# Last layer norm by quarters, Gram products taken before the transposes

### What does this kernel compute?

```python
x = x + _L0_ffn_ref(_layernorm(x))          # 8 experts, top 2: two gathered rows per node, each with its share
xn = _layernorm(x, axis=-1)
x = x + _L1_gnn_ref(xn, ...) + _L1_mix_ref(xn[None], L1_mix_W_v, L1_mix_W_theta)[0]
...
def _L1_mix_ref(X, W_v, W_theta):
    XW_v = X @ W_v.T
    theta_X = X @ W_theta.T
    first_term = jnp.mean(XW_v, axis=1, keepdims=True)
    kv = jnp.einsum('bnd,bne->bde', theta_X, XW_v)
    second_term = X @ kv / (n * math.sqrt(d))
    return first_term + second_term
```

### What was edited?

The rows are added and normed by quarters of two tiles instead of halves of four, each quarter with a square root of its own. TensorE takes the Gram products of a half first and transposes the half behind them; the job order has the second half's transposes behind `gram`, and VectorE and ScalarE follow: they read the first half's transposes after the second quarter and the second half's after `gram`. Of the unread products (in calls of `keep_busy`, by its count) 34 stay in one place, where 47, 4 and 2 were in three. The numbers of the later norms move up by two. Left out below are two hunks that only move such numbers.

```diff
@@ -158,7 +158,7 @@
             stages.append((f"xT{v + 1}", visit_tiles(v + 1), "AD"))
         stages.append((f"u1.{v}", n, "D"))
     stages += [(f"hT{VISITS - 1}", 2 * visit_tiles(VISITS - 1), "AD"), (f"down_e{VISITS - 1}", visit_tiles(VISITS - 1), "A")]
-    stages += [("wv_T", 4, "AD"), ("wth_T", 4, "AD"), ("x3_T", 8, "AD"), ("gram", 4, "AD"), ("gwv", 4, "AD"),
+    stages += [("wv_T", 4, "AD"), ("wth_T", 4, "AD"), ("x3_T", 4, "AD"), ("gram", 4, "AD"), ("x3_T", 4, "AD"), ("gwv", 4, "AD"),
                ("kv", 4, "AD"), ("mean", 1, "A"), ("fc_T", 4, "AD"), ("xkv", 8, "D"), ("h", 8, "D"), ("h_T", 4, "AD"),
                ("w0_T", 1, "A"), ("w1_T", 2, "AD"), ("agg0", 2, "D"), ("h_T", 4, "AD")]
     for g in range(2):
@@ -1088,10 +1088,8 @@
 
             weight_transpose("wv_T", "l1_wv")
             weight_transpose("wth_T", "l1_wth")
+            keep_busy(JOB["gram"], 34)
             for c in range(2):
-                keep_busy(JOB_AT["x3_T", 4 * c], 4 if c else 47)
-                pe.wait_ge(ln_ready, 4 * DEPTH + 5 + c)
-                half_transposes("x3_T", G, c)
                 for t in range(4 * c, 4 * c + 4):
                     pe.wait_ge(x_lo_ready, t + 1)
                     for m in range(NK):
@@ -1103,6 +1101,7 @@
                                       t == 0, t == NT - 1)
                         if t == NT - 1:
                             mm.then_inc(job_full, 1)
+                half_transposes("x3_T", G, c)
 
             def square_jobs(stage, left, right):
 
@@ -1115,7 +1114,6 @@
                     mm.then_inc(job_full, 1)
 
             slot = lambda name: W[:, slot_of[name] % SLOTS, :, :]
-            keep_busy(JOB["gwv"], 2)
             evacuated("gram", 4)
             square_jobs("gwv", slot("kv"), slot("l1_wv"))
             keep_busy(JOB["kv"], 3)
@@ -1610,12 +1608,17 @@
             y_out(VISITS - 1)
             hi_slot("wv_T", "l1_wv")
             hi_slot("wth_T", "l1_wth")
-            for c in range(2):
-                ln_sqrt(LN1 + 2 + c, c)
-                act.wait_ge(ln_ready, LN1 + 2 + c)
-                for t in range(4 * c, 4 * c + 4):
+            for quarter in range(4):
+                if quarter == 0:
+                    act.activation(sqrt_warm[:, :], lneps[:, :], ACT.Sqrt)
+                two = slice(2 * quarter, 2 * quarter + 2)
+                act.wait_ge(var_ready, LN1 + 2 + quarter)
+                act.activation(sd[:, two], mv[:, two, 1], ACT.Sqrt, bias=lneps[:, :]).then_inc(std_ready, 1)
+                act.wait_ge(ln_ready, LN1 + 2 + quarter)
+                for t in (2 * quarter, 2 * quarter + 1):
                     act.activation(x_pair[:, t, 0, :], G[:, t, :], ACT.Copy).then_inc(x_hi_ready, 1)
-                hi_half("x3_T", op_a, c)
+                if quarter == 1:
+                    hi_half("x3_T", op_a, 0)
 
             def hi_square(stage, dst):
 
@@ -1627,6 +1630,7 @@
                     act.activation(dst[:, 0, m * D:(m + 1) * D], bank(n), ACT.Copy).then_inc(job_act, 1)
 
             hi_square("gram", W[:, slot_of["kv"] % SLOTS, :, :])
+            hi_half("x3_T", op_a, 1)
             hi_square("gwv", gwv)
             hi_slot("kv", "kv")
             n = JOB["mean"]
@@ -1660,7 +1664,7 @@
                     split_hi("cnt1.1")
                     split_hi("cnt1.2")
                 else:
-                    ln_sqrt(LN1 + 4, 0)
+                    ln_sqrt(LN1 + 6, 0)
 
             def relu(stage, i, layer):
 
@@ -2199,18 +2203,26 @@
             h_lo(VISITS - 1)
             lo_slot("wv_T", "l1_wv")
             lo_slot("wth_T", "l1_wth")
-            for c in range(2):
-                for t in range(4 * c, 4 * c + 4):
+            for quarter in range(4):
+                two = (2 * quarter, 2 * quarter + 1)
+                for t in two:
                     dve.wait_ge(gathered[t], 32)
                     for i in range(2):
                         link(dve.scalar_tensor_tensor(out=X[:, t, :], in0=y_got[:, 2 * t + i, :], scalar=share[:, i, t:t + 1], in1=X[:, t, :],
                                                       op0=ALU.mult, op1=ALU.add))
-                    row_stats(t)
-                half_norm(LN1 + 2 + c, c, G)
-                for t in range(4 * c, 4 * c + 4):
+                    link(dve.bn_stats(stats[:, t % 4, :], X[:, t, :]))
+                    ins = dve.bn_aggr(mv[:, t, :], stats[:, t % 4, :])
+                ins.then_inc(var_ready, 1)
+                dve.wait_ge(std_ready, LN1 + 2 + quarter)
+                link(dve.reciprocal(rstd[:, two[0]:two[1] + 1], sd[:, two[0]:two[1] + 1]))
+                for t in two:
+                    ins = dve.tensor_scalar(G[:, t, :], X[:, t, :], mv[:, t, 0:1], rstd[:, t:t + 1], ALU.subtract, ALU.mult)
+                ins.then_inc(ln_ready, 1)
+                for t in two:
                     dve.wait_ge(x_hi_ready, t + 1)
                     dve.tensor_tensor(x_pair[:, t, 1, :], G[:, t, :], x_pair[:, t, 0, :].bitcast(F32), ALU.subtract).then_inc(x_lo_ready, 1)
-                lo_half("x3_T", op_a, c)
+                if quarter == 1:
+                    lo_half("x3_T", op_a, 0)
 
             def lo_square(stage, dst, m):
 
@@ -2221,6 +2233,7 @@
 
             for m in range(NK):
                 lo_square("gram", W[:, slot_of["kv"] % SLOTS, :, :], m)
+            lo_half("x3_T", op_a, 1)
             dve.wait_ge(job_done, DONES[JOB_AT["x3_T", 7]])
             for m in range(NK):
                 ins = dve.tensor_reduce(sum_part[:, m, :], op_a[:, :, m * N:(m + 1) * N].bitcast(F32), AX_X, ALU.add)
@@ -2273,7 +2286,7 @@
                 ts = slice(4 * c, 4 * c + 4)
                 flags = nib[:, ts, :, :].rearrange("p t g j -> p t (g j)")
                 flags16 = nib[:, ts, :, :].rearrange("p t g j -> p (t g) j")
-                dve.wait_ge(ln_ready, LN1 + 4 + c)
+                dve.wait_ge(ln_ready, LN1 + 6 + c)
                 link(dve.tensor_scalar(flags, G[:, ts, 16:80], 0.5, None, ALU.is_gt))
                 link(dve.tensor_tensor(flags16, flags16, cnt16[:, 0, :].unsqueeze(1).to_broadcast([P, 16, 16]), ALU.mult))
                 link(dve.tensor_reduce(nibv[:, 0, ts, :].rearrange("p t g -> p (t g)"), flags16, AX_X, ALU.max))
```

More of the change, by code:

```diff
@@ L1675, in _ @@
                 if i == 0:
-                    ln_sqrt(LN1 + 5, 1)
+                    ln_sqrt(LN1 + 7, 1)
                 if i:
@@ L2332, in _ @@
                     if g == 1 and t == 4:
-                        half_norm(LN1 + 4, 0, G)
+                        half_norm(LN1 + 6, 0, G)
                         nibbles(0)
@@ L2407, in _ @@
                 if i == 0:
-                    half_norm(LN1 + 5, 1, G)
+                    half_norm(LN1 + 7, 1, G)
                     nibbles(1)
```

### What does the profiler show before the change?

How to read it: one execution, slowest core, us unless ns; L and a number is a source line. 1 busy time by engine, 2 the same in 40 slices (tenths; PEclk the granted TensorE clock), 3 DMA queues, 4 the chain that set the end, 5 groups by cost and what they waited for, 6 DMA issues and landing times.

```text
span 1754.7 us, 21179 instructions
## 1 busy us (share of the span) xinstructions
PE 1690.2 (96%) x8425; PEld 1366.3 (78%) x8425; DVE 1062.5 (61%) x1657; ACT 727.2 (41%) x964; POOL 978.7 (56%) x527
## 2 busy tenths in 40 slices
PE   7999999999999999999999999999999999999997
PEld 6778678887777768888878778877777778888873
DVE  7788987999767986443285434233342566432386
ACT  4637644333555753432223565555655221211112
POOL 3448423567778887775605866776666542334312
PEclk9999999999999999999999999999999999999998
DMA  9952121554432223332608777777775502121001
GB/s 291 251 153 25 1 75 42 150 120 96 71 46 25 2 3 71 72 49 48 210 1 293 270 252 262 271 242 265 255 246 183 171 8 72 49 72 67 6 0 48
DMA packets 147665, 212.13 MB, mean 121 GB/s; under 512 B 43724, under 2 KB 60336, under 8 KB 147472
## 3 DMA queue, kind: packets, MB, share of 16 engines
q1 hardware_dynamic: 98464, 176.96, 30.9%
q0 software_dynamic: 43984, 18.84, 9.0%
q10 hardware_dynamic: 5120, 14.99, 2.6%
HBM read 186.69 MB, written 30.08 MB: 124 GB/s over the span
## 4 chain that ended last, share of the span: by engine, by line
PE 80%; DVE 13%; ACT 2%; issue 2%; DMA 2%; ACTq 0%; SPq 0%; POOL 0%; DVEq 0%
PE PS L684 21%; PE PS L686 21%; PE PS L685 21%; PE PS L890 3%; PE PS L915 3%; PE PS L900 2%; PE PS L727 1%; PE PS L844 1%; DMA w_row<-in_edge_weight_dram 1%; PE PS L672 1%; DVE h_op L2164 1%; PE PS L1069 1%; PE PS L874 1%; DVE X L2206 1%; DVE stats L1716 1%
## 5 line engine op out<-in xcount | busy, mean ns | idle before, releaser
L2442 POOL TENSOR_TENSOR W<-raw,W 128x2048 fp32r<-128x2048 f32 x34 | 162.6, 4784 | 248.2 <-ACT W L1293 248.2
L2523 POOL DMA_INDIRECT table_w<-edge_add,edge_ix x128 | 210.5, 1644 | 105.3 <-DMA table_w<-edge_add,edge_ix 67.4
L2523 POOL DMA_INDIRECT table_c<-edge_add,edge_ix x128 | 208.9, 1632 | 70.6 <-issue 35.1
L684 PE MATMUL PS<-op_b,W 128*128 128x512 f32 x576 | 226.0, 392 | 0.4 <-DVE op_b L2249 0.4
L685 PE MATMUL PS<-op_b,W 128*128 128x512 f32 x576 | 224.3, 389 | 0.0
L686 PE MATMUL PS<-op_b,W 128*128 128x512 f32 x576 | 224.2, 389 | 0.0
L684 PE MATMUL PS<-W,op_a 128*128 128x512 f32 x480 | 188.3, 392 | 4.2 <-DVE W L1749 2.1
L686 PE MATMUL PS<-W,op_a 128*128 128x512 f32 x480 | 187.1, 390 | 0.0
L685 PE MATMUL PS<-W,op_a 128*128 128x512 f32 x480 | 187.0, 390 | 0.0
L2566 POOL TENSOR_TENSOR W<-raw,W 128x2048 fp32r<-128x2048 f32 x30 | 143.4, 4792 | 44.3 <-ACT W L1549 44.3
L1293 ACT ACTIVATE W<-raw 128x2048 fp32r<-128x2048 f32 x40 | 76.8, 1923 | 156.6 <-PE PS L686 122.8
(11 more groups left out here) (436 smaller groups left out, 3884.9 us busy)
## 6 DMA issues: line engine op xcount, KB each, us to landing
raw<-in_L_ffn_w_dram SPq DMA_DIRECT2D x46, 1024.0 KB, 6.1
raw_e<-in_L_ffn_w_dram SPq DMA_DIRECT2D x22, 1024.0 KB, 5.6
raw_v<-in_L_ffn_w_dram SPq DMA_DIRECT2D x22, 1024.0 KB, 5.2
raw<-in_L_mix_W_dram SPq DMA_DIRECT2D x16, 1024.0 KB, 5.6
raw<-table_c SPq DMA_DIRECT2D x10, 1024.0 KB, 5.1
key_row<-key_dram SPq DMA_DIRECT2D x32, 256.0 KB, 4.1
w_row<-in_edge_weight_dram SPq DMA_DIRECT2D x32, 256.0 KB, 5.3
table_w<-zero POOLq DMA_DIRECT2D x4, 1024.0 KB, 8.8
```

The source lines that it names most:

```text
L684: pe.matmul(ps, lhs_hi, rhs_hi, start=start, stop=False)
L2442: pool.tensor_tensor(lo_at, raw[:, r % 2, :], hi_at.bitcast(F32), ALU.subtract).then_inc(lo_done, 1)
L2523: pool.indirect_dma_start(out=tb, out_offset=bass.IndirectOffsetOnAxis(ap=edge_ix[:, i, c:c + 1].bitcast(U32), axis=0), in_=edge_add[:, i, ...
```

### How fast was the old version?

| | before |
|---|---|
| median of 3 runs | 1762.57 us (1750.88 to 1762.64) |
| profiled execution, its own time | 1756.47 us |
| its span | 1754.7 us |
| TensorE busy in the span | 1690.2 us, 96% |
| VectorE busy | 1062.5 us, 61% |
| ScalarE busy | 727.2 us, 41% |
| GpSimd busy | 978.7 us, 56% |

### Faster or slower?

The kernel needs nearly the same time, 0.33% more.

| | before | after |
|---|---|---|
| median of 20 runs each, taken together | 1759.97 us (1750.88 to 1777.61) | 1766.16 us (1757.90 to 1768.43) |
| span of the profiled execution | 1754.7 us | 1766.3 us |
| TensorE busy | 1690.2 us | 1688.0 us |
| VectorE busy | 1062.5 us | 1061.6 us |
| mean granted clock | 0.993 | 0.988 |

The ratio is 1.0033, 95% interval [1.0022, 1.0045]: the changed kernel is slower by 5.8 us on 1760, between 3.9 and 7.9. Only fast runs enter the ratio, so the 1777.61 us, which lies over 1.5% above the fastest run of before, does not.

What follows compares the result with a forecast made beforehand. TensorE was taken to bound the kernel as a whole, but VectorE this stage. A square starting about 5.3 us later and 1 us for the clock gave +6 us on 1762.6; the forecast was 1767 us, range 1755 to 1775.

Steps and rivals of the forecast that it cites:

- Quarters of 8.4 us, the first low part 7.7 us after the first add: VectorE's quarter: about half the half's work plus 0.3 us root and 0.7 us wait; first low part near 1392, not 1397.8.
- VectorE is held by the transposes for some 6 us: First half's transposes stand behind Gram products of tiles 2 and 3; VectorE idle from 1401 to 1407, free near 1409.7.
- The idle TensorE's clock may fall, which costs 1 us: TensorE idles some 9 us near 1408 to 1417 without unread products; its clock may fall, put at 1 us.
- The removed unread products save nothing: TensorE in this stage: dropping unread products saves no time, as TensorE was waiting in them.
- The second half's subtraction (2.4 us) comes behind Gram's low parts and is absorbed by 1.52 us, which leaves 0.9: VectorE after Gram: 2.4 us subtraction, no longer hidden, precedes the four sums; partly absorbed by its former 1.52 us wait.
- The next square starts 5.3 us later, the kernel takes 6 us more: End of the stage: following square starts about 5.3 us later; with 1 us for the clock, +6 us on 1762.6.
- 1767 us: Whole kernel: forecast time, range 1755 to 1775; chance 0.96 of staying within 1%.
- The other side: VectorE is not held, about 1760 us: Strongest opposing case: transposes do not hold VectorE, last products end near 1425.5, kernel about 1760 us; no chance of its own.

### Why was the prediction right, and where its terms were off?

**The main cause.** VectorE works through its list in order and is held for 7.89 us at the transposes of the first half, which TensorE now makes behind the 24 Gram products of tiles 2 and 3. The adds and norms of tiles 4 to 7 stand behind that wait, and everything later is fed by them. Of the 7.89 us, 6.48 are the late place of the transposes and 1.41 a fallen clock of TensorE ahead of them: with unread products in the gaps the clock held at 1.00 and the wait was 6.48 us. With nothing changed but these transposes put back on time, ahead of the products of tiles 2 and 3, the kernel took 1758.63 us against 1757.59 for the one before (ratio 0.9998, interval [0.9984, 1.0012]). The stage from the first add to the `kv` square took 56.22 us, where the changed kernel takes 64.90 and the kernel before 57.10.

The Trainium skill says in "PSUM — Partial Sum Buffer", section "Engine vs sequencer instructions", that the queues of ScalarE, VectorE and GpSimd are strict first in, first out. By that rule the ready rows of tile 4 cannot pass the waiting subtraction, and the trace agrees: no VectorE instruction runs between 1404.12 and 1412.02, though tile 4's rows lay ready by about 1398.2 (an estimate: its gathers were issued by 1391.85, and the slowest of the sixteen took 6.3 us to land).

**The balance of the stage.** Its length was 57.10 us before.

- Quarters alone, with the old order, cost 4.9 us (62.01 us): a root and a wait for ScalarE per quarter, and the split of one quarter ahead of the norm of the next. 0.73 us of this is a norm that took 1.73 us instead of 1.00.
- Taking Gram's products early, with the transposes on time, gives 5.8 us back (56.22). From the end of the last norm to the start of Gram's low parts 5.9 us are saved (5.83 instead of 11.74), as only the 24 products of the last two tiles stand there, where all 48 of the half and its transposes stood. Behind that 0.8 us are lost (16.60 instead of 15.78), and 0.7 us is the long norm, which this run did not have.
- Putting the first half's transposes behind the products of tiles 2 and 3 costs 8.7 us (64.90): 7.89 us of wait, and again the long norm of 1.73 us.

The sum is the 7.8 us by which the stage grew in the profiles, or 7.1 without the long norm. The times show 5.8 us, in an interval of 3.9 to 7.9. The profiled execution of the changed kernel was the second slowest of its twenty (1768.17 us, clock 0.988), so its stage is likely to overstate the loss.

Point by point:

- *Quarters of 8.4 us, the first low part 7.7 us after the first add.* Right: 8.33 us, and 7.8 us (1386.65 to 1394.46). The terms given for the quarter (half of the half's 15.28 us, 0.3 and the 0.7 again) add up to 8.6 and not to 8.4; the half's share already holds 0.35 of a wait of 0.7.
- *VectorE is held by the transposes for some 6 us.* Right in kind, and right in size where the clock is held: 6.48 us with unread products in the gaps. In the changed kernel it was 7.89.
- *The idle TensorE's clock may fall, which costs 1 us.* This term was put in the wrong place. The expected fall, in the long idle stretch ahead of tile 4, did come (0.50 of full speed, which is 1.2 of 2.4 GHz), but it cost nothing: TensorE finished tiles 4 and 5 just as tile 6 was ready, at 1430.6, and from tile 4's first add to the start of Gram's low parts it is 20.53 us (1414.42 to 1434.95), against 20.50 (1409.26 to 1429.76) where unread products held the clock. A fall that had not been foreseen came earlier: after 3.30 us of idle time ahead of tile 2 the products slowed from 0.23 to 0.43 us, ahead of the very transposes that VectorE waits for. It cost 1.41 us. "TensorE: Matmul & The Clock Gate" of the Trainium skill, section "Wait — 56ns, not 53.3ns?", gives 426.7 ns from start to start for 512 columns at the low clock, and the trace agrees with 0.43 us. For the high clock it gives 215.7 ns; these float32 products keep 0.23 us, and for this kernel the measured figure counts.
- *The removed unread products save nothing.* Right as to the waits: putting 32 of them into the gaps did not lengthen the kernel (1763.25 us, ratio 1.0029, against 1.0033 for the change). What their lack allows, the fallen clock, costs 1.41 us of the stage.
- *The second half's subtraction (2.4 us) comes behind Gram's low parts and is absorbed by 1.52 us, which leaves 0.9.* Right. From the first product of `gwv` to the first of `kv` it is 12.91 us before (1428.51 to 1441.42) and 13.72 after (1437.83 to 1451.55): 0.8 us more, of the subtraction's 2.48.
- *The next square starts 5.3 us later, the kernel takes 6 us more.* The next square started 7.8 us later in the profile. With unread products in the gaps, so with the clock held and without the long norm, it started 5.6 us later (62.71 against 57.10): the 5.3 us were nearly right for what they counted. The mis-sized terms are the clock (1.41 us in this place, for 1 us elsewhere) and a norm that took 1.73 us instead of 1.00, which nothing before showed.
- *1767 us.* Measured 1766.16, but part of this nearness is luck. The start of the sum, 1762.57 us from three runs, was 2.6 us above the median of twenty, 1759.97. Its sum of +6 us would give 1768.6, and the forecast says 1767 without a reason. Of the figures of the change, +6 us is near the 5.8 us of the times, and below the 7.8 us of the profiled stage.
- *The other side: VectorE is not held, about 1760 us.* That is the kernel with the transposes on time: 1758.63 us.

Two things stay open. Whether the kernel with the transposes on time is faster than the one before at all: its stage is 0.9 us shorter, which is below what the times can tell. And how much the clock costs in a typical execution: the 1.41 us come from one profile of each kernel, and the times do not show them.

### What carries over to other kernels?

When a consumer engine works in order, moving a producer's job back delays everything that stands behind the consumer's read of it, ready or not. So for each read, ask what the engine has to do next, and put the job that frees it first, even ahead of work that could start sooner. Smaller pieces pay only through the work that they let start early: quarters with the old order lost 4.9 us of the stage, and early products won 5.8 us back. An idle gap costs clock where the products after it are on the path; where the engine then waits again, the slow products are free.

### What was not expected of the hardware?

In the first place TensorE's clock fell under work, not in the gap. After 3.30 us of idle time ahead of tile 2, the first products kept 0.23 us, and only from 1404.4 on were they 0.43 us apart, until about 1407.8. In the 9.6 us of idle time later, the granted clock was still 1.00 from 1415 to 1418 and 0.50 from 1418 to 1421, so it fell more than 5 us after TensorE's last instruction ended at 1412.66. The changed kernel's stretches:

```profile
1403.58:1404.30 0.72, 0.72 (x3) 0.63 (x4) 0.54 (x1) 0.00 (x0) 0.72 (x2) 1.00 0.04 1
1404.30:1405.30 1.00, 1.00 (x5) 0.73 (x4) 0.00 (x0) 0.00 (x0) 1.00 (x3) 0.51 0.10 1
1412.00:1415.00 3.00, 0.66 (x7) 0.42 (x4) 2.98 (x5) 1.45 (x3) 3.00 (x7) 1.00 0.04 2
1415.00:1418.00 3.00, 0.00 (x0) 0.00 (x0) 2.86 (x6) 0.00 (x0) 3.00 (x7) 1.00 0.12 2
1418.00:1421.00 3.00, 0.00 (x0) 0.00 (x0) 2.36 (x6) 0.44 (x2) 3.00 (x7) 0.50 0.17 33
```

With the transposes on time the fall came sooner: the last Gram product ahead of the gap ended at 1409.74, the granted clock was 1.00 from 1410.7 to 1411.7, 0.70 from 1411.7 to 1412.7 and 0.50 behind that. So the time since TensorE's last product alone did not tell when the clock would fall, in the gap or behind it.

The norm of 1.73 us coincides with GpSimd's clearing of three tiles. It starts within them, in the changed kernel and with the quarters alone:

```profile
1400.17 0.54 POOL L2608 MEMSET w_a<- 128x512 f32 x1
1400.64 0.44 POOL L2608 MEMSET w_r<- 128x384 f32 x1
1400.99 0.41 POOL L2608 MEMSET w_n<- 4x384 f32 x1
```

The norm there runs from 1400.40 to 1402.13. With the transposes on time the same three ended at 1400.96 and the norm, begun at 1401.21, took 1.00 us; in the two kernels with unread products in the gaps, too, the norm began just behind the clearing and took 1.01 and 1.00 us. Not every VectorE instruction was longer: in the kernel before the three (1397.78 to 1399.01) fell within the split of the low parts, which took 2.50 us, as it did in the second half without them.

"SBUF — State Buffer" of the Trainium skill, section "SBUF: two separate sides", has VectorE and GpSimd share one pair of ports. A GpSimd instruction, or a VectorE instruction in a mode that uses two ports, holds the pair for its whole length, and one with two inputs in SBUF meets only GpSimd instructions that read SBUF. A clearing reads nothing, so the split is as that rule has it, and the norm is if it runs in such a mode, which no run here shows. No run moved the clearing alone, so the cause of the 0.73 us is argued and not shown.
